# Batch 1's queries and keys ahead of batch 0's maxima, with filler products on TensorE

### Which function is being tuned?

```python
x = x + tanh(g_xattn[0]) * _L0_xattn_ref(_layernorm(x), ctx_2048, w_qkv, w_proj, b_proj)
x = x + tanh(g_ffn[0])   * _L0_ffn_ref(_layernorm(x), weight, bias)        # ternary weights, int8 input
x = x + tanh(g_xattn[1]) * _L1_xattn_ref(_layernorm(x), ctx_2048, mask, W_in, b_in, g_res, g_init)
x = x + tanh(g_ffn[1])   * _L1_ffn_ref(_layernorm(x), rhs)                 # int8 by int8

def _L0_xattn_ref(x, context, w_qkv, w_proj, b_proj):   # 16 heads of 16 channels
    q, k, v = heads(x @ w_qkv.T)
    k, v = concat(context keys, k), concat(context values, v)     # 120 + 256 keys
    attn = softmax(q * scale @ k.T)
    return merge(attn @ v) @ w_proj.T + b_proj
```

### What does the change do?

In body(-1) the maxima of batch 0 start at step 12 instead of step 4: three each at steps 12 and 13, two at each later one. TensorE gets products of ones into an unused bank that nobody reads: six after the setup, three, two and eight at steps 1, 6 and 11, and one behind each score ahead of step 20. GpSimd splits batch 1's first half before the contexts' norm and batch 0's negated maxima. The row that goes under batch 0's queries is sent by ScalarE's queue; SyncE sends batch 1's first stack before the other transfers of that body. The copy of batch 1's context keys moves into body(-2). GpSimd's half of a memset goes to VectorE, in two pieces ahead of the weights. One DMA of the first keys moves from ScalarE's queue to SyncE's.

```diff
+        OPEN = 12
+        THREES = H * T - LEAD - 2 * (HS - OPEN)
...
-        def maxima_of(u):
-
-
+        def maxima_of(b, u):
+
+            if b == -1:
+                counts = [0] * OPEN + [3] * THREES + [2] * (HS - OPEN - THREES)
+                return [(1, j // T, j % T) for j in range(sum(counts[:u]), sum(counts[:u + 1]))]
             counts = [1, 1, 1, 2, 2, 1] * NG
...
-                if isinstance(b, int) and b == -1:
+                if b == -1:
                     sp.wait_ge(s_counts, 2)
                     sp.dma_start(count_dram.rearrange("b (h l) -> h b l", l=HEX), counts_sb[:, :, :]).then_inc(d_counts, 16)
-                    load_cx()
+                    stack(1, par, 0)
                     sp.wait_ge(d_counts, 16)
                     sp.dma_start(steps[:, 0, :], count_dram).then_inc(d_counts, 16)
-                    rows_0()
+                    load_cx()
+                    keep_input()
+                    load_x()
+                    stack(1, par, 1)
+                    return
...
             def keys_pad():
                 pool.memset(k6[0:KR, :, :, KEYS:KEYP], 0.0).then_inc(s_const, 1)
-                pool.wait_ge(s_const, 20)
-                pool.wait_ge(s_xb, 4)
-                pool.memset(k6_ones[:, KON // 2:, :], ONES_PAIR).then_inc(s_const, 1)
-                own_wait(pool, s_const, 21)
...
             def body(i, par):
                 b, opp = i * 2 + par, 1 - par
+                if b == -1:
+
+                    norm(2)
+                    split(-1, 0, i, par, opp)
+                    contexts(0, opp)
+                    split_neg(0, 0, b)
+                    add_bias(2)
+                    split(-1, 1, i, par, opp)
+                    return
...
                 pe.transpose(pv_ps[0:NP, 0:NB], ends[:, :], ident[0:NB, 0:NB]).then_inc(s_set_pe, 1)
+                pe.wait_ge(s_const, N_ONES)
+                busy(pe, 6, wide=True)
...
                             scores(b + 1, opp, i + (par + 1) // 2, h, t)
+                            if b == -1 and u < JOBS["v"][1]:
+                                busy(pe, 1, wide=True)
...
-                    all_scores(others)
+                    all_scores(which[1:])
+                    if b == -1:
+                        busy(pe, {1: 3, 6: 2, OPEN - 1: 8}.get(u, 0), wide=True)
...
-            dve.memset(k6_ones[:, 0:KON // 2, :], ONES_PAIR).then_inc(s_k6, 1)
+            dve.memset(k6_ones[:, 0:3 * KON // 4, :], ONES_PAIR).then_inc(s_k6, 1)
 
             def weights_qkv():
 
+                dve.memset(k6_ones[:, 3 * KON // 4:, :], ONES_PAIR).then_inc(s_k6, 1)
...
-                    if u == AT["cxp"] and live(b + 2):
...
+                    if u == AT["cxp"] and live(b + 2) and b != -1:
+                        context_keys(b, i, par)
+                    if b == -2 and u == AT["q"] + 1:
+                        context_keys(-1, -1, 1)
...
                         neg_rows(b + 1, i + (par + 1) // 2, opp, 0)
+                        if b == -1:
+                            wait_taken(act, b, "neg0")
+                            act.dma_start(q6[KR:KM, 2 * opp, :, :], negT[:, 0, :]).then_inc(d_neg[2 * opp], 16)
```

More of the change, by code:

```diff
@@ L364, in own_wait_taken @@
             own_wait(e, s_free[JOBS[name][0]], job_no(b, name) + 1)
-        def maxima_of(u):
+        def maxima_of(b, u):
+            if b == -1:
+                counts = [0] * OPEN + [3] * THREES + [2] * (HS - OPEN - THREES)
+                return [(1, j // T, j % T) for j in range(sum(counts[:u]), sum(counts[:u + 1]))]
             counts = [1, 1, 1, 2, 2, 1] * NG
-            for j in range(sum(counts[:u]), sum(counts[:u + 1])):
-                yield (0, H - LEAD // T + j // T, j % T) if j < LEAD else (1, (j - LEAD) // T, j % T)
+            return [(0, H - LEAD // T + j // T, j % T) if j < LEAD else (1, (j - LEAD) // T, j % T)
+                    for j in range(sum(counts[:u]), sum(counts[:u + 1]))]
         def iterations(e, body, setup={}):
@@ L381, in flamingo_two_layers @@
         N_IDENT = 4
+        N_ONES = 7
         N_IOTA = 15
-        N_CONST = 21
+        N_CONST = 20
         N_W = 4
@@ L435, in stack @@
                             sp.dma_start(q6[rows, r, :, :], parts[:, m, part, 0:S]).then_inc(d_stack[r], 16)
-                        if K_PART[slot] == part and not (first and part < 2):
+                        if K_PART[slot] == part and not (first and part == 0):
                             sp.dma_start(k6[rows, r, :, 0:KEYS], parts[:, m, part, S:FC]).then_inc(d_stack[r], 16)
@@ L449, in body, with load_x, keep_input @@
                     sp.dma_start(q6[KR:KM, 2 * par + 1, :, :], negT[:, 1, :]).then_inc(d_neg[2 * par + 1], 16)
-                if live(b + 5):
+                def load_x():
                     sp.wait_ge(s_stat0, (b + 4) * 4)
                     sp.dma_start(xs[:, b + 5, :, :], x_rows[b + 5]).then_inc(d_x[opp], 16)
-                if live(b + 1):
-                    own_wait(sp, s_u, (b + 1) * 4 + 4)
+                def keep_input():
+                    sp.wait_ge(s_u, (b + 1) * 4 + 4)
                     sp.dma_start(input_dram[b + 1], u_in[0:NP, opp, :]).then_inc(d_dep[opp], 16)
+                if live(b + 5) and b != -1:
+                    load_x()
+                if live(b + 1) and b != -1:
+                    keep_input()
                 if isinstance(b, int) and b == 0:
@@ L558, in split, with contexts @@
                 pool.tensor_tensor(parts[:, m, 2, :], f, parts[:, m, 1, :], ALU.subtract).then_inc(s_split, 1)
+            def contexts(B, par):
+                c = B * 4
+                pool.wait_ge(s_csq, B + 1)
+                pool.tensor_scalar(csq[0:NP, 1:2], csq[0:NP, 0:1], 1.0 / CC, RMS_EPS, ALU.mult, ALU.add).then_inc(s_u, 1)
+                pool.wait_ge(s_u, c + 1)
+                pool.tensor_tensor(csq[0:NP, 2:3], csq[0:NP, 1:2], mhalf[0:NP, 0:1], ALU.pow).then_inc(s_u, 1)
+                pool.wait_ge(s_u, c + 2)
+                if live(B - 2):
+                    pool.wait_ge(d_dep[par], B // 2 * 16)
+                pool.tensor_scalar(u_in[0:NP, par, :], cx[0:NP, par, 0:C], 0.0, csq[0:NP, 2:3], ALU.add, ALU.mult).then_inc(s_u, 1)
+                pool.wait_ge(s_u, c + 3)
+                pool.tensor_tensor(u_in[0:NP, par, :], u_in[0:NP, par, :], ginit[0:NP, :], ALU.mult).then_inc(s_u, 1)
@@ new lines, in norm @@
+            def norm(B):
+                pool.wait_ge(s_stat0, (B + 1) * 4)
+                pool.tensor_scalar(rn0[:, 0, :], mv0[:, :, 1], 1.0, LN_EPS, ALU.mult, ALU.add).then_inc(s_rn0, 1)
+                pool.wait_ge(s_rn0, B * 3 + 1)
+                if live(B - 1):
+                    pool.wait_ge(s_xn, B * 2)
+                pool.tensor_tensor(rn0[:, 1, :], rn0[:, 0, :], mhalf[:, 0:T], ALU.pow).then_inc(s_rn0, 1)
+                pool.wait_ge(s_rn0, B * 3 + 2)
+                pool.tensor_tensor(rn0[:, 2, :], rn0[:, 1, :], mv0[:, :, 0], ALU.mult).then_inc(s_rn0, 1)
@@ new lines, in add_bias, with distances @@
+            def add_bias(B):
+                pool.wait_ge(s_xn, B * 2 + 2)
+                if B == 0:
+                    pool.wait_ge(s_bias, 2)
+                for t in range(T):
+                    pool.tensor_tensor(xs[:, B, t, :], xs[:, B, t, :], bias_p[:, :], ALU.add).then_inc(s_xb, 1)
+            def distances(b, i, par):
+                own_wait(pool, d_plug[par], i * 16 + 16)
+                pool.tensor_scalar(plug[0:NP, par, :], plug[0:NP, par, :], 1.0, iota_n[0:NP, :], ALU.mult, ALU.add).then_inc(s_dist, 1)
+                if live(b - 2):
+                    own_wait(pool, d_pow[par], (i - 1) * 16 + 16)
+                own_wait(pool, s_dist, b * 3 + 1)
+                pool.tensor_scalar(gath[0:NP, par, :], plug[0:NP, par, :], -1.0 - FAR, 0.0, ALU.mult, ALU.add).then_inc(s_dist, 1)
+                own_wait(pool, s_dist, b * 3 + 2)
+                pool.tensor_scalar(gath[0:NP, par, :], gath[0:NP, par, :], FAR * S, 0.0, ALU.min, ALU.max).then_inc(s_dist, 1)
+                own_wait(pool, s_dist, b * 3 + 3)
+                pool.tensor_tensor(gath[0:NP, par, :], gath[0:NP, par, :], plug[0:NP, par, :], ALU.add).then_inc(s_plug, 1)
@@ L560, in body, with row_norm @@
+            def row_norm(B):
+                own_wait(pool, s_x1, B * 6 + 4)
+                pool.tensor_copy(mv1[:, B * T:B * T + T], mvt[:, :, :]).then_inc(s_std, 1)
+                pool.tensor_scalar(rs[:, :], mvt[:, :, 1], 1.0, LN_EPS, ALU.mult, ALU.add).then_inc(s_std, 1)
+                own_wait(pool, s_std, B * 3 + 2)
+                pool.tensor_tensor(rs1[:, B * T:B * T + T], rs[:, :], mhalf[:, 0:T], ALU.pow).then_inc(s_std, 1)
             def body(i, par):
                 b, opp = i * 2 + par, 1 - par
+                if b == -1:
[6 more added lines that the diff above has]
+                    return
@@ L564, in body @@
                 if live(b + 1):
[L565 to L577, removed]
-                if live(b + 3):
[L579 to L590, removed]
```

(32 more changed lines are left out.)

### Where does the old version spend its time?

The page is one execution under the profiler, slowest core; times in us unless marked ns, Lnnn a source line. Parts: engine busy times, 40 slices in busy tenths (PEclk is TensorE's granted clock), DMA queues, the critical chain, the costliest instruction groups (busy, mean ns, idle before and its releaser), DMA issues. The chain is left out here.

```text
span 1088.8 us, 26285 instructions
## 1 busy us (share of the span) xinstructions
PE 1035.0 (95%) x8590; PEld 708.4 (65%) x8590; DVE 873.8 (80%) x2218; ACT 794.8 (73%) x1731; POOL 699.9 (64%) x1348
## 2 busy tenths in 40 slices
PE   4799999999999999999999999999999988999994
PEld 3456666666666666666666666666666555888873
DVE  6767888887888887788888878888887866999996
ACT  3367777777777777777777777777777747999983
POOL 6556666666666666666666666666666214677776
PEclk8799999999999999999999999999999999999996
DMA  7765555664556555555556555555555311233332
GB/s 150 101 114 109 112 111 109 106 106 106 107 111 117 108 108 106 107 112 108 113 110 111 113 110 112 110 107 108 100 99 93 72 30 33 65 110 98 99 110 78
DMA packets 140907, 111.30 MB, mean 102 GB/s; under 512 B 15650, under 2 KB 136932, under 8 KB 140772
## 3 DMA queue, kind: packets, MB, share of 16 engines
q1 hardware_dynamic: 140068, 109.07, 49.3%
q10 hardware_dynamic: 704, 0.55, 0.3%
HBM read 30.33 MB, written 16.32 MB: 43 GB/s over the span
## 5 line engine op out<-in xcount | busy, mean ns | idle before, releaser
L943 DVE TENSOR_REDUCE neg<-ms_ps 128x1 f32<-128x376 f32 x1024 | 526.6, 544 | 161.6 <-PE ms_ps L701 156.0
L1033 ACT ACTIVATE probs<-st_ps 128x512 f32<-128x512 f32 x768 | 443.1, 604 | 25.0 <-PE st_ps L691 24.3
L701 PE MATMUL ms_ps<-qk 96*128 96x376 bf16 x1024 | 334.2, 327 | 11.5 <-DMA qk<-parts 5.6
L691 PE MATMUL st_ps<-qk 99*128 99x256 bf16 x1536 | 295.0, 274 | 1.5 <-DMA qk<-negT 1.2
L691 PEld LDWEIGHTS st_ps<-qk 99*128 99x128 bf16 x1536 | 133.7, 98 | 126.6 <-issue 40.5
L716 PE MATMUL pv_ps<-probs,v 128*32 128x256 f32 (+1 forms) x3072 | 194.5, 383 | 0.0
L739 PE MATMUL misc<-xnT,wqkvT 128*128 128x256 f32 x512 | 155.3, 387 | 1.6 <-DVE wqkvT L825 0.9
L701 PEld LDWEIGHTS ms_ps<-qk 96*128 96x128 bf16 x1024 | 98.9, 97 | 76.0 <-DVE neg L943 49.2
L716 PEld LDWEIGHTS pv_ps<-probs,v 128*32 128x32 f32 (+1 forms) x3072 | 96.1, 110 | 55.9 <-ACT probs L1033 12.0
L552 POOL TENSOR_SCALAR parts<-qk 128x632 bf16<-128x632 f32 x63 | 45.4, 721 | 125.2 <-ACT qk L1101 125.2
L739 PEld LDWEIGHTS misc<-xnT,wqkvT 128*128 128x128 f32 x512 | 92.3, 195 | 6.5 <-ACT qk L1081 1.8
(11 more groups left out here) (205 smaller groups left out, 1771.4 us busy)
## 6 DMA issues: line engine op xcount, KB each, us to landing
qk<-parts SPq DMA_DIRECT2D x253, 94.0 KB, 3.6
qk<-parts SPq DMA_DIRECT2D x128, 158.0 KB, 3.7
qk<-parts SPq DMA_DIRECT2D x256, 64.0 KB, 3.5
out_dram<-xn SPq DMA_DIRECT2D x32, 256.0 KB, 2.2
xs<-in_x SPq DMA_DIRECT2D x31, 256.0 KB, 2.9
cx<-in_ctx SPq DMA_DIRECT2D x32, 240.0 KB, 4.0
recurrence_input<-u_in SPq DMA_DIRECT2D x32, 120.0 KB, 2.8
plug<-plugs SPq DMA_DIRECT2D x32, 120.0 KB, 3.5
```

Of the source, the lines that this page charges most:

```text
L691: mm = pe.matmul(st_ps[u % SR][:, j * S:(j + 1) * S], k6[0:KM, r, h, k * P:(k + 1) * P], q6[0:KM, r, h, :], start=True, stop=True)
L701: pe.matmul(ms_ps[t][:, 0:KEYS], q6[0:KR, r, h % HU, t * P:(t + 1) * P], k6[0:KR, r, h % HU, 0:KEYS], start=True, stop=True).then_inc(s_ms, 1)
L943: dve.tensor_reduce(neg[:, m, t, h % HU:h % HU + 1], ms_ps[t][:, 0:KEYS], AX.X, ALU.max, negate=True).then_inc(s_red, 1)
L1033: act.activation(probs[:, u % PR, :], st_ps[u % SR][:, :], ACT.Exp).then_inc(s_exp, 1)
```

### How fast was the old version?

| what | us |
|---|---|
| median of 3 runs | 1089.87 (1089.73 to 1090.08) |
| the profiled execution | 1090.61 |
| its span | 1088.8 |
| TensorE (PE) busy | 1035.0 (95%) |
| VectorE (DVE) busy | 873.8 (80%) |
| ScalarE (ACT) busy | 794.8 (73%) |
| GpSimd (POOL) busy | 699.9 (64%) |

### Faster or slower?

New time over old: 0.9951, so close to no change.

The changed kernel took 1086.77 us (median of 8 runs, 1085.15 to 1088.28) against 1090.7 us before (median of 8 runs, 1089.73 to 1093.98). The ratio is 0.9951, with a 95% interval of 0.9937 to 0.9966: faster by 0.49%, some 5.3 us. The two medians by themselves lie 3.9 us apart (0.36%), since the ratio is not formed from them.

A forecast was written before the change was run, and what follows sets the result against it. TensorE was taken to set the pace once attention runs, so the end moves with batch 0's attention start and TensorE's later idling or slow running. 2.2 + 1.6 + 1.0 = 4.8 us, from 1089.87 to about 1085.1, range 1081.8 to 1088.0.

The forecast's parts named there:

- earlier start of batch 0's attention: Ahead of the attention: queries and keys pass the wait for batch 0's stacked keys; start near 44.6 instead of 46.84, 2.2 us gained.
- the time behind it: After batch 0's attention starts: 1.6 us from the vanished wait for batch 1's stack and 1.0 us from the clock.
- The first: Ahead of the attention: batch 1's keys copied out at 29 to 30 us, the 26 maxima running together from about 30.5.
- The second: Before the attention's start: the negated maxima's transpose and transfer stay hidden behind the last ten maxima.
- The run of maxima: VectorE, ahead of the attention: 26 maxima at 0.51 us each take 13.4 us, plus a start of about 0.4.
- The fillers: TensorE ahead of the attention: the early products of ones fall into waits and cost nothing.
- The wait for the stack: TensorE in batch 0's attention: batch 1's stack lands well before it is asked for, so the 1.60 us wait goes.
- The waits for VectorE: TensorE's 2.6 us of waiting for VectorE, mostly while that computes the boundaries, stay.
- The clock: In 50 to 60 us, clock 0.83 cost some 1.5 us of work; without the long gap, 1.0 us comes back.
- The way to a slower time: Fillers at the lower clock stretch 26 maxima to 19.5 us; attention near 50.5, time about 1091; slower was given 0.06.

### Why was the prediction right, and which terms of it were not?

The forecast was 1085.1 us (1081.8 to 1088.0), 4.8 us gained; the measured median was 1086.77 us, and the ratio of 0.9951 is a gain of 5.3 us (the medians alone give 3.9). The sum came out right in part by luck, for its terms did not: the forecast put 2.2 us on an earlier start of batch 0's attention and 2.6 us on the time behind it. The profiles show 0.41 and 4.59 us up to one and the same wait for a maximum in batch 1's scores.

**The main cause: batch 1's queries and keys are made ahead of batch 0's maxima, so that GpSimd can split batch 1's first half while it waits for those maxima; TensorE then spends 16.37 instead of 20.96 us on the first stretch of the attention.** Before, GpSimd waited 7.75 us for the maxima, and its program had the split behind them. Ahead of them it could have begun only with the keys, which were copied out from 37.12 to 37.71 us; the split took 4.5 us (41.39 to 45.85) and would have run past 40.33, when the maxima came. On GpSimd's timeline, before and then after:

```profile
40.33 0.21 POOL L535 TENSOR_SCALAR negp<-neg 128x16 bf16<-128x16 f32 x1 [7.75 <-DVE neg L943]
...
41.39 0.72 POOL L552 TENSOR_SCALAR parts<-qk 128x632 bf16<-128x632 f32 x1
```

```profile
32.75 0.72 POOL L563 TENSOR_SCALAR parts<-qk 128x632 bf16<-128x632 f32 x1 [4.23 <-ACT qk L1140]
...
41.74 0.20 POOL L546 TENSOR_SCALAR negp<-neg 128x16 bf16<-128x16 f32 x1 [2.23 <-DVE neg L978]
```

The split moved from 41.39 to 32.75 us, into that wait, so that the stack was there when batch 0's attention asked for batch 1's scores. Of the 4.59 us, TensorE's idle time gave 2.76 and its busy time 1.83. From then on TensorE works almost without a gap, so the lead lasted until the last attention (5.29 us). With GpSimd's order kept and the maxima back among the query and key products, the kernel took 1093.85 us, 0.17% over the one before: without early keys the early split delays batch 0's maxima, and the whole gain is gone. With the maxima in one run but the split and the stack back in their old place, it took 1088.75 us, 0.34% under the one before. So the new place of the maxima brings a good part of the gain without the early split. What the split adds shows in one profile only (0.91 us ahead of before at that wait, where the changed kernel is 5.00 ahead; 1.40 us of the difference are a slower opening); by the times, 0.34% (0.17 to 0.50) and 0.49% (0.34 to 0.63) cannot be told apart. The smaller parts of the change (memset, context keys, queues) were not tried by themselves; with the maxima put back they gained nothing.

**The start of the attention was forecast at 44.6 us and came at 46.43 (46.84 before).** Two steps failed. The first had batch 1's keys copied out at 29 to 30 us and the maxima running from 30.5. In the profiled execution the copy was at 31.91, because the key products ran at the lower clock (0.50 in 26 to 29 us; 3.40 us for all eight), and the eight fillers then stood between them and the first score, which came at 33.44. This step is not always missed: without the eight fillers the clock was 1.00 there, the key products took 1.99 us and the copy came at 28.98; without any filler it came at 29.57. The second had the transfer of the row of negated maxima hidden behind the last ten maxima. In those two kernels, with the copy in time, TensorE waited 4.56 and 0.87 us for that transfer, and the attention still started only at 46.80 and 45.74. The run of maxima itself was as forecast, 0.50 us for each of the first 19.

**The fillers were said to cost nothing; they bring nothing either.** Without them the kernel took 1087.52 us, ratio 0.9955 (0.9940 to 0.9971), which cannot be told from the changed kernel's 0.9951; with them alone, 1092.92 us, ratio 1.0013 (1.0000 to 1.0026). In the profiles they seem to cost: the last output transposes came 1.72 us earlier without them, and 1.60 us later with them alone than before. These are single profiles, and one execution's opening alone differed by 1.40 us.

**The wait for the stack was to go, and did** (1.60 us). **The waits for VectorE were to stay at 2.6 us and fell to 1.4.** Batch 0's start has three small VectorE steps for the boundaries. They took 0.97, 0.81 and 0.95 us before, beside GpSimd's split, and 0.59, 0.67 and 0.27 us after, when only the first of them still met it; TensorE's waits around them fell from 2.05 to 0.77 us. **The clock was to give back 1.0 us and gave 1.83 us of busy time:** in 55 to 59 us it had been 0.57 behind idle gaps of TensorE, and now stays at 1.00 without the gaps, with or without fillers. The stretches before:

```profile
50.00:55.00 5.00, 2.17 (x10) 1.04 (x11) 3.47 (x6) 2.16 (x6) 2.85 (x7) 1.00 1.15 127
55.00:59.00 4.00, 4.00 (x20) 2.55 (x24) 1.84 (x6) 1.24 (x3) 2.85 (x6) 0.57 1.19 129
```

After, TensorE was busy for 4.63 of the 5 us from 50 to 55, and the clock was 1.00 in both stretches.

**The way to a slower time,** fillers at the lower clock that stretch the run of maxima, did not come about: the clock was 1.00 in that run (33.44 to 46.43 us).

Not all of the gain shows in every execution. In the profiled one of the changed kernel, 3.04 us went in the row stages, where the clock fell to 0.65 and 0.50 between 904 and 912 us after a stretch (900 to 904 us) with TensorE busy for 2.54 of 4 us. Before, a similar stretch (905 to 909 us, 2.82 of 4) was followed by no fall. The same products also ran slowly, for a shorter time, in the profiles of three of the trial kernels: without fillers, with the maxima back among the products, and with the split back in its old place. They did not in the kernel before, in the one without eight of the fillers, and in the one with the fillers alone. So, with one profile of each, neither the order nor the fillers by themselves decide it. What does stays open; the runs of the changed kernel spread over 3.1 us, those of the kernel before over 4.3 us.

### What carries over to other kernels?

When an engine waits for a result, look for work of the next item that could fill the wait, and ask what keeps that work from being ready; here it was the place of a batch's query and key products in another engine's program. Two jobs that share an engine can only both be early if one fits into the other's wait: put first without that, it just delays the other. With the split early and the maxima back in their old place, the first stretch of the attention became 4.5 us shorter, but the attention started 6.2 us later (1.6 us of them from the fillers). A wait behind a later start also looks shorter without anything having been gained, so two kernels are compared at a point behind both. Products that nobody reads are worth a test without them: a busier program may hold the clock by itself.

### What did the runs show of the hardware that was not expected?

VectorE's boundary steps end with GpSimd's operation beside them. On the two engines' timeline, before:

```profile
47.99 1.39 POOL L554 TENSOR_TENSOR qk<-qk,parts 128x632 f32<-128x632 f32 x1
48.54 0.97 DVE L872 TENSOR_SCALAR xs<-xs 32x256 f32<-32x256 f32 x1
...
50.27 1.62 POOL L558 TENSOR_TENSOR parts<-qk,parts 128x632 bf16<-128x632 f32 x1
...
51.08 0.95 DVE L878 TENSOR_SCALAR xs<-xs 32x256 f32<-32x256 f32 x1
```

and after, where GpSimd was done before the last of them:

```profile
47.23 1.39 POOL L569 TENSOR_TENSOR parts<-qk,parts 128x632 bf16<-128x632 f32 x1
...
48.17 0.59 DVE L907 TENSOR_SCALAR xs<-xs 32x256 f32<-32x256 f32 x1
...
50.19 0.27 DVE L913 TENSOR_SCALAR xs<-xs 32x256 f32<-32x256 f32 x1
```

The three that overlap end 0.13 to 0.14 us after GpSimd's operation (49.51 and 49.38, 52.03 and 51.89, 48.76 and 48.62); the one with GpSimd idle took 0.27 us. The Trainium skill, page "SBUF — State Buffer", section "Who interferes with whom", says that a VectorE operation in a two-port mode and a GpSimd operation exclude each other for the whole instruction, and that the second one blocks. The trace agrees: steps that were merely slowed would not end at the same distance of 0.13 to 0.14 us behind three GpSimd operations. Whether they ran in such a mode the trace does not show.

A transfer of 12 KB, the row of negated maxima, took from 2.7 us (43.71 to 46.43, changed kernel) to 7.41 us (39.39 to 46.80, without the eight fillers) from its issue to its use, and in the second case TensorE waited 4.56 us for it while the DMA share stood at 1.12; in the first case the share was 0.26. Work that becomes ready sooner can end up waiting for a small transfer instead.
